# Bias product of the mixture of experts as a split product over 48 rows, its gates rounded and split before the product

### What is the reference?

```python
gatew = (jax.nn.one_hot(topk_idx, E, dtype=xf.dtype) * topk_w[..., None]).sum(1)
y = jnp.zeros_like(xf)
for e in range(E):
    h = jax.nn.silu(xf @ w1[e].T + b1[e]) * (xf @ w3[e].T + b3[e])
    y = y + gatew[:, e:e + 1] * (h @ w2[e].T + b2[e])
hs = jax.nn.silu(xf @ sw1.T + sb1) * (xf @ sw3.T + sb3)
y = y + hs @ sw2.T + sb2
```

### Which lines change?

The bias product becomes an fp32r product over 48 rows: the weights hold the rounded biases twice and their low part once, the gates the high part, the low part and the high part again. ScalarE makes an extra rounded copy of each turned block of gates, GpSimd subtracts it to get the low part, and SyncE stores both parts to DRAM (`store_parts`) beside the full gates. `rows_of` reads 32 rows and then 16 rows in place of 16, it is issued after the third pair of spread gates of a tile in place of before the first, and ScalarE rounds the 48 rows in the third unit of a tile (`round_rows`) before TensorE may use them. VectorE's preparation of the biases has two more small instructions.

```diff
+B2_PARTS = 3
+        b2_c = sb("b2_c", [B2_PARTS * E, P])
+        b2_w = sb("b2_w", [B2_PARTS * E, P], F32R)
+        gate_parts = nc.dram_tensor("gate_parts", (NF, 2, E, TILE), F32).ap()
+        rows_r = [sb(f"rows_r{k}", [B2_PARTS * E, TILE], F32R) for k in range(2)]
+        expert_rows = [room(6 * T + k * TILE, TILE)[0:B2_PARTS * E, :] for k in range(2)]
...
+            def store_parts(t):
+
+                k = [t in tiles for tiles in TURNS].index(True)
+                if t == TURNS[k][0]:
+                    sp.wait_ge(s("gates_lo"), k + 1)
+                    for j, tile in enumerate(TURNS[k]):
+                        at = slice(j * CH * E, (j + 1) * CH * E)
+                        for part, turned in enumerate((turned_hi[k][:].bitcast(F32), turned_lo[k])):
+                            sp.dma_start(gate_parts[tile, part].rearrange("e (c k) -> c e k", c=CH),
+                                         turned[at, :]).then_inc(s(f"rows_stored{k}"), 16)
+
             def rows_of(t):
 
                 k = [t in tiles for tiles in TURNS].index(True)
-                sp.wait_ge(s(f"rows_stored{k}"), 16 * len(TURNS[k]))
-                ge(sp, s("down_done"), UNITS * (t - 2) + 1)
-                sp.dma_start(expert_rows[t % 2], gate_rows[t]).then_inc(s(f"rows_in{t % 2}"), 16)
+                sp.wait_ge(s(f"rows_stored{k}"), 3 * 16 * len(TURNS[k]))
+                ge(sp, s("rows_hi"), t - 1)
+                to = expert_rows[t % 2]
+                sp.dma_start(to[0:2 * E, :], gate_parts[t].rearrange("a e n -> (a e) n")).then_inc(s(f"rows_in{t % 2}"), 16)
+                sp.dma_start(to[2 * E:, :], gate_parts[t, 0]).then_inc(s(f"rows_in{t % 2}"), 16)
...
-                if u == 0:
+                spread_gates(n)
+                if u == 1:
+                    store_parts(t)
+                if u == 2:
                     rows_of(t)
-                spread_gates(n)
...
+            def gates_low(k):
+                n = CH * E * len(TURNS[k])
+                pl.tensor_tensor(turned_lo[k][0:n, :], turned_gates[k][0:n, :], turned_hi[k][0:n, :].bitcast(F32),
+                                 ALU.subtract).then_inc(s("gates_lo"), 1)
+
+            for k in range(FIRST_TURNS):
+                pool.wait_ge(s("first_turned"), k + 1)
+                gates_low(k)
...
+                        a.activation(turned_hi[k][0:n, :], bank[0:n, 2 + k, 0:P], ACT.Copy)
                         a.activation(turned_gates[k][0:n, :], bank[0:n, 2 + k, 0:P], ACT.Copy).then_inc(s("first_turned"), 1)
...
+            def round_rows(t):
+                k = t % 2
+                act.wait_ge(s(f"rows_in{k}"), 2 * 16 * (t // 2 + 1))
+                ge(act, s("down_done"), UNITS * (t - 2) + 1)
+                a.activation(rows_r[k][:], expert_rows[k], ACT.Copy).then_inc(s("rows_hi"), 1)
...
+                if u == LAG - 1 and t < NF:
+                    round_rows(t)
...
-                    pe.wait_ge(s(f"rows_in{k}"), 16 * (t // 2 + 1))
-                    mm(to, b2_c[:], expert_rows[k], start=False, stop=False)
+                    pe.wait_ge(s("rows_hi"), t + 1)
+                    mm(to, b2_w[:], rows_r[k][:], start=False, stop=False)
...
-                v_.tensor_scalar(b2_c[:], b2_raw[0:E, :], wmean[0:E, 51:52], None, ALU.add).then_inc(s("b2_done"), 1)
+                link(v_.tensor_scalar(b2_c[:], b2_raw[rows, :], wmean[rows, 51:52], None, ALU.add))
+                link(v_.tensor_copy(b2_w[:], b2_c[:]))
+                v_.tensor_tensor(b2_w[low, :], b2_c[low, :], b2_w[low, :].bitcast(F32), ALU.subtract).then_inc(s("b2_done"), 1)
```

More of the change, by code:

```diff
@@ L192, in stack_model @@
         decay1 = sb("decay1", [NS, 1])
-        b2_c = sb("b2_c", [E, P])
+        b2_c = sb("b2_c", [B2_PARTS * E, P])
+        b2_w = sb("b2_w", [B2_PARTS * E, P], F32R)
         wmean = sb("wmean", [P, 64])
@@ L263, in stack_model @@
         gate_rows = nc.dram_tensor("gate_rows", (NF, E, TILE), F32).ap()
-        expert_rows = [room(6 * T + k * TILE, TILE)[0:E, :] for k in range(2)]
+        gate_parts = nc.dram_tensor("gate_parts", (NF, 2, E, TILE), F32).ap()
+        turned_hi = [sb(f"turned_hi{k}", [P, P], F32R) for k in range(len(TURNS))]
+        turned_lo = [room(at, P) for at in (4 * T + 6 * P, 4 * T + 7 * P, *(5 * T + TILE + i * P for i in range(4)))]
+        rows_r = [sb(f"rows_r{k}", [B2_PARTS * E, TILE], F32R) for k in range(2)]
+        expert_rows = [room(6 * T + k * TILE, TILE)[0:B2_PARTS * E, :] for k in range(2)]
         SLOTS = 4
@@ L510, in _ @@
                     sp.dma_start(x1[:, T:], io["token_x"][:, T:]).then_inc(s("foreign_in"), 16)
-                    sp.dma_start(b2_raw[0:E, :], io["b2"]).then_inc(s("b2_in"), 16)
+                    sp.dma_start(b2_raw[0:B2_PARTS * E, :], io["b2"]).then_inc(s("b2_in"), 16)
                     sp.dma_start(w_l1[:], io["w_l1"]).then_inc(s("l1_w_in"), 16)
@@ L541, in spread_gates @@
                     sp.wait_ge(*((s("window_ps"), summed_to(CH * (NF - 1))) if n == 0 else (s("xo_done"), CH * NF)))
+                if u == 0:
+                    k = [t in tiles for tiles in TURNS].index(True)
+                    sp.wait_ge(s(f"rows_stored{k}"), 16 * len(TURNS[k]))
                 sem, _ = slot_in(n)
@@ L705, in _ @@
                     low(v)
+                for k in range(FIRST_TURNS, len(TURNS)):
+                    if v == unit_of("turn_gates", k) + 1:
+                        pool.wait_ge(s("spare_read"), reads_before(step_of["turn_gates", k], SPARE) + 1)
+                        gates_low(k)
                 if v == unit_of("o", NO - 1) + 3:
@@ L974, in beside @@
                         n = CH * E * len(TURNS[k])
+                        a.activation(turned_hi[k][0:n, :], side_bank("turn_gates", k)[0:n, 0:P], ACT.Copy)
                         a.activation(turned_gates[k][0:n, :], side_bank("turn_gates", k)[0:n, 0:P], ACT.Copy).then_inc(
@@ L1818, in centre_down_bias @@
                 dve.wait_ge(s("b2_in"), 16)
-                link(v_.reduce_sum(wmean[0:E, 50:51], b2_raw[0:E, :], axis=AX))
-                link(v_.tensor_scalar(wmean[0:E, 51:52], wmean[0:E, 50:51], -1.0 / P, None, ALU.mult))
-                v_.tensor_scalar(b2_c[:], b2_raw[0:E, :], wmean[0:E, 51:52], None, ALU.add).then_inc(s("b2_done"), 1)
+                rows, low = slice(0, B2_PARTS * E), slice(2 * E, B2_PARTS * E)
+                link(v_.reduce_sum(wmean[rows, 50:51], b2_raw[rows, :], axis=AX))
+                link(v_.tensor_scalar(wmean[rows, 51:52], wmean[rows, 50:51], -1.0 / P, None, ALU.mult))
+                link(v_.tensor_scalar(b2_c[:], b2_raw[rows, :], wmean[rows, 51:52], None, ALU.add))
+                link(v_.tensor_copy(b2_w[:], b2_c[:]))
+                v_.tensor_tensor(b2_w[low, :], b2_c[low, :], b2_w[low, :].bitcast(F32), ALU.subtract).then_inc(s("b2_done"), 1)
             def ternary_sums(part):
@@ L2366 @@
         "w_moe": np.ascontiguousarray(np.concatenate([up("w1"), up("w3"), down.reshape(P, -1)], 1)),
-        "b2": np.ascontiguousarray(ffn("b2")),
+        "b2": np.ascontiguousarray(np.concatenate([ffn("b2")] * B2_PARTS)),
         "tern_w": np.ascontiguousarray(np.concatenate(
```

### What does the profiler show before the change?

The page is one execution under the profiler, slowest core; times in us unless marked ns, Lnnn a source line. Parts: engine busy times, 40 slices in busy tenths (PEclk is TensorE's granted clock), DMA queues, the critical chain, the costliest instruction groups (busy, mean ns, idle before and its releaser), DMA issues.

```text
span 502.2 us, 6637 instructions; the slowest of 8 cores (500.0 to 502.2 us)
## 1 busy us (share of the span) xinstructions
PE 461.5 (92%) x1952; PEld 311.8 (62%) x1952; DVE 391.5 (78%) x625; ACT 250.9 (50%) x440; POOL 325.0 (65%) x317
## 2 busy tenths in 40 slices
PE   7698899999999998999999999988989869999896
PEld 5465555656464644556777777766765547867675
DVE  2879777889888989879988697768689984877443
ACT  1544344343453534246556556444546424557996
POOL 2869998889798979306757758684746735675000
PEclk9989999999999999999999999999899998999999
DMA  8720101010100000034322142231212212220001
GB/s 216 260 75 1 43 1 43 0 44 0 42 15 28 1 1 0 0 103 142 104 89 92 57 127 98 80 93 46 83 63 65 89 42 75 79 86 0 1 1 42
DMA packets 15638, 30.45 MB, mean 61 GB/s; under 512 B 3028, under 2 KB 4452, under 8 KB 15348
## 3 DMA queue, kind: packets, MB, share of 16 engines
q1 hardware_dynamic: 15044, 29.72, 18.9%
q10 hardware_dynamic: 432, 0.28, 0.3%
q0 software_dynamic: 128, 0.04, 0.0%
HBM read 29.21 MB, written 0.82 MB: 60 GB/s over the span
## 4 chain that ended last, share of the span: by engine, by line
PE 57%; DVE 24%; issue 7%; ACT 5%; POOL 4%; DMA 1%; DVEq 0%; POOLq 0%; ACTq 0%
PE bank L1264 12%; PE bank L1449 6%; PE bank L1451 5%; PE bank L1450 5%; PE bank L1293 4%; DVE work L2024 3%; DVE work L2031 3%; PE bank L1186 3%; PE bank L1169 2%; POOL h_lo L691 2%; PE bank L1290 2%; DVE work L2129 2%; DVE work L1771 2%; PE bank L1218 1%; PE bank L1329 1%
## 5 line engine op out<-in xcount | busy, mean ns | idle before, releaser
L691 POOL TENSOR_TENSOR h_lo<-work,h_hi 128x512 fp32r<-128x512 f32 x81 | 105.8, 1309 | 94.1 <-ACT h_hi L942 83.1
L1029 ACT ACTIVATE bank<-bank,vec 128x512 f32<-128x512 f32 x72 | 47.2, 656 | 64.9 <-PE bank L1451 64.9
L1449 PE MATMUL bank<-t_hi,w_lo 128*128 128x512 f32 x162 | 70.8, 437 | 1.2 <-DVE work L2024 0.9
L942 ACT ACTIVATE h_hi<-work 128x512 fp32r<-128x512 f32 x81 | 50.8, 627 | 31.1 <-DVE work L2031 27.1
L1451 PE MATMUL bank<-t_hi,w_hi 128*128 128x512 f32 x162 | 65.2, 402 | 0.0
L1450 PE MATMUL bank<-t_lo,w_hi 128*128 128x512 f32 x162 | 64.8, 400 | 0.0
L593 POOL TENSOR_TENSOR x<-work 128x1024 f32<-128x1024 f32 x28 | 54.9, 1961 | 13.4 <-issue 12.2
L2031 DVE TENSOR_TENSOR work<-work,bank 128x512 f32<-128x512 f32 x72 | 49.5, 687 | 3.3 <-ACT bank L1029 0.9
L593 POOL TENSOR_TENSOR work<-work 128x1024 f32<-128x1024 f32 x21 | 40.6, 1948 | 10.6 <-ACT work L761 5.3
L1449 PEld LDWEIGHTS bank<-t_hi,w_lo 128*128 128x128 f32 x162 | 31.3, 193 | 13.7 <-issue 3.1
L2024 DVE SCALAR_TENSOR_TENSOR work<-bank,vec,single_b 128x512 f32<-128x512 f32 x36 | 27.0, 750 | 14.7 <-PE bank L1451 10.8
(11 more groups left out here) (340 smaller groups left out, 1050.3 us busy)
## 6 DMA issues: line engine op xcount, KB each, us to landing
single_b<-gate_rows SPq DMA_DIRECT2D x72, 128.0 KB, 3.0
prod_b<-gate_rows SPq DMA_DIRECT2D x72, 128.0 KB, 2.9
xT<-in_keys_x SPq DMA_DIRECT2D x8, 512.0 KB, 3.8
x<-in_token_x SPq DMA_DIRECT2D x1, 1792.0 KB, 10.4
x<-in_w_moe SPq DMA_DIRECT2D x1, 1728.0 KB, 14.6
x<-in_token_x SPq DMA_DIRECT2D x1, 512.0 KB, 10.2
tern_w<-in_tern_w SPq DMA_DIRECT2D x1, 512.0 KB, 3.8
out<-work SPq DMA_DIRECT2D x4, 128.0 KB, 1.7
```

Source lines behind the costliest of these rows:

```text
L691: pl.tensor_tensor(h_lo[v % DEEP][:], hid[v % DEEP], h_hi[v % DEEP][:].bitcast(F32), ALU.subtract).then_inc(s("h_lo_done"), 1)
L942: a.activation(h_hi[v % DEEP][:], hid[v % DEEP], ACT.Copy).then_inc(s("h_hi_done"), 1)
L1029: a.activation(gate_bank(v), gate_bank(v), ACT.Silu, bias=vcol("b1", u)).then_inc(s("silu_done"), 1)
L1449: mm(to, w_lo[:, blk, :], hi, start=start, stop=False)
```

### How long did it take before?

| what | us |
|---|---|
| median of 3 runs | 505.24 (505.02 to 554.09) |
| profiled execution, its own time | 504.36 |
| span of its slowest core | 502.2 |
| PE busy in the span | 461.5 (92%) |
| DVE busy | 391.5 (78%) |
| POOL busy | 325.0 (65%) |
| ACT busy | 250.9 (50%) |
| gates broadcast from `gate_rows`, issue to landing | 3.0 (`single_b`), 2.9 (`prod_b`) |

### What did the forecast say?

The prediction took TensorE to set the pace for most tiles of the expert units, with VectorE's loop deciding in later stretches. It summed 505.2 - 6.3 + 2.0 to about 501 us, predicting 501.0 us, between 497.0 and 505.5.

### Did it help?

The edit hardly moved the run time (+0.44%).

The changed kernel takes 508.12 us in the median of 9 runs (505.91 to 527.68), the kernel before 505.24 us in 9 runs beside it. In some executions the cores of one die or of both run at a lower granted clock and take some per cent longer; such runs are left out of every ratio and comparison here, and cores with a granted clock under 0.96 out of every mean over cores. The ratio is 1.0044, with a 95% interval of 1.0024 to 1.0065: slower by 0.2% to 0.65%, where 0.8% faster was forecast. The profiled execution took 509.15 us, its slowest core (core 7) 507.3 us, the others 500.0 to 506.2 us.

The account below looks back on a forecast made before the run.

Parts of the forecast that it names:

- One fp32r product takes the place of the fp32 one, independent of its 48 rows: Each tile's bias product: 0.23 us in place of 1.05 us, saving 0.8 us, whether 48 rows or 16.
- late start: Product behind each tile's fp32 bias product starts after 0.44 us, not 0.23 us; with it the saving reaches 1.0 us.
- TensorE sets the pace for most tiles, six of nine count in full and three at a third: Expert units: of 7 to 9 us TensorE time, six tiles return 5.4 us and three 0.9 us, 6.3 us in all.
- VectorE, ScalarE and GpSimd have room: Expert units, early 25 us stretch: TensorE is busy all the time at full clock, these three engines are not.
- The additions cost 2.0 us: Small instructions perhaps 0.5 us, first tile's late rows 1 to 1.5 us, fourth tile perhaps 0.5 us; ScalarE's rounding mostly idle time.
- The strongest way to the other side is the queue, with ScalarE's wait in order: Queue waits for stored parts, hands over spread gates late; five blocks at 2 us cost 10 us, ending about 509 us.

Follow-up runs that it names:

- the cheap product alone: Kernel before, fp32 bias product replaced by an fp32r product over 48 rows already there, experts' bias left out, no other new work: 506.3 us in each of two runs.

### Why was the prediction wrong?

**The main cause.** The change saves TensorE 0.63 us in each of nine tiles, 5.7 us, and all of it is lost again as long as GpSimd's subtraction of 1.3 us stands in each unit of the loop (the 81 units of experts, from the first silu to the last). With an fp32r product over 48 rows put in alone, on operands that are there already and with none of the other work, the kernel took 506.3 us beside 504.7 to 506.5 us, with a loop of 230.5 us against 230.4 us. With GpSimd's subtraction cut from 512 to 8 columns, the same exchange of products shortened the loop from 213.1 to 207.8 us, and from 211.6 to 206.7 us on cores that were at the full clock throughout: 86% of the saving or more came through. The subtraction is thus what turns the gain into nothing.

**How it is lost.** It comes back as waits of TensorE. With the cheap product alone its idle time in the loop rose from 11.8 to 16.4 us, 4.6 of the 5.7 us: waits that VectorE ended from 3.8 to 6.0 us, waits that GpSimd ended from 3.3 to 5.0 us, and those of ScalarE from 0.6 to 1.4 us. GpSimd's are the products that spread inverse roots and wait for the small steps that refine them, which stand in GpSimd's order between the subtractions; with the subtraction cut they are gone (0 us with either product). On VectorE operations became longer. The earlier down product brings the hidden values and GpSimd's subtraction about 0.6 us forward, and some of VectorE's side operations, which had fallen between two subtractions, fall beside one. VectorE's operations together take 3.3 us more in the loop with the cheap product alone (192.3 to 195.6 us).

The changed kernel lost most in tile 5, 31.3 us before and 33.2 us after in the mean. Most of that stands on four cores, with 34.3 to 34.7 us; the other four took 31.6 to 32.0 us, no more than the longest of the kernel before (30.4 to 32.0 us). On one of the four (core 2) the timeline of VectorE before has

```profile
361.58 0.22 DVE L1890 TENSOR_TENSOR late_gates<-logits,late_gates 128x64 f32<-128x64 f32 x1
361.84 0.49 DVE L2038 TENSOR_SCALAR work<-tern_w,gam 128x512 f32<-128x512 f32 x1
365.00 0.41 DVE L1892 SCALAR_TENSOR_TENSOR late_gates<-late_gates 128x64 f32<-128x64 f32 x1
365.44 0.49 DVE L2040 TENSOR_SCALAR work<-tern_w,gam 128x512 f32<-128x512 f32 x1
```

and after the change, for the same four operations on the same core, with GpSimd's two operations beside the first two,

```profile
357.81 1.35 POOL L690 TENSOR_TENSOR t_lo<-x,t_hi 128x512 fp32r<-128x512 f32 x1
358.04 1.20 DVE L1940 TENSOR_TENSOR late_gates<-logits,late_gates 128x64 f32<-128x64 f32 x1
359.12 1.27 POOL L724 TENSOR_TENSOR h_lo<-work,h_hi 128x512 fp32r<-128x512 f32 x1
359.27 1.41 DVE L2088 TENSOR_SCALAR work<-tern_w,gam 128x512 f32<-128x512 f32 x1
...
363.36 0.98 DVE L1942 SCALAR_TENSOR_TENSOR late_gates<-late_gates 128x64 f32<-128x64 f32 x1
364.38 1.42 DVE L2090 TENSOR_SCALAR work<-tern_w,gam 128x512 f32<-128x512 f32 x1
```

1.61 us have become 5.01 us. This core had come to this place 2.9 us earlier than before, and TensorE had to wait for VectorE there. The lead is not the product's saving: at the start of tile 5 it was 0.7 us, less than the 0.9 us by which the loop had begun earlier on this core, and the rest arose in the first units of the tile, where the kernel before was at half clock and the changed kernel was not:

```profile
350.30:353.70 3.40, 3.40 (x9) 2.61 (x9) 1.39 (x6) 1.49 (x4) 0.94 (x2) 0.50 0.35 86
```

```profile
350.30:353.70 3.40, 3.40 (x16) 2.49 (x14) 2.23 (x6) 3.32 (x8) 1.82 (x4) 1.00 0.35 99
```

TensorE's product of the next layer's input, before and after:

```profile
371.61 1.10 PE L1541 MATMUL bank<-work,in_ws 128*128 128x512 f32 x2 [1.43 <-DVEq L2216]
```

```profile
371.44 2.02 PE L1588 MATMUL bank<-work,in_ws 128*128 128x512 f32 x2 [3.14 <-DVEq L2266]
```

It starts at nearly the same time, 371.4 against 371.6 us. But the wait is 3.14 us and not 1.43 us, and behind it the product takes 2.02 us in place of 1.10 us: from 371.5 to 378.3 us this core was granted half the clock (1.2 in place of 2.4 GHz), as the stretch of the changed kernel shows against the one before.

```profile
371.50:378.30 6.80, 6.69 (x30) 4.95 (x30) 6.14 (x11) 3.61 (x6) 2.61 (x2) 1.00 0.17 40
```

```profile
371.50:378.30 6.80, 6.80 (x18) 5.07 (x19) 6.06 (x14) 2.42 (x4) 1.80 (x2) 0.50 0.11 39
```

The silu of the next tile then starts at 376.5 us, where it was at 374.3 us before: 2.9 us ahead has become 2.2 us behind. All four cores with a tile 5 over 34 us were at half clock for 6.8 us from about 372 us on; the runs do not part what the longer waits and what the clock behind them cost there. Over the whole loop the clock is not the main thing, though: with the cheap product alone the time at half clock was 12.2 us against 11.9 us, and the saving was gone all the same.

**The steps of the prediction, one by one.**

- "One fp32r product takes the place of the fp32 one, independent of its 48 rows": right. The term was mis-sized: 0.8 to 1.0 us were expected for each tile, 0.63 us was measured (1.05 to 0.42 us from start to start). The new product took 0.42 us and not the 0.23 us of a product in the steady sequence, and the product behind it took 0.34 us in both kernels, so the "late start" gave nothing back. That made 5.7 us out of 7 to 9 us.
- "TensorE sets the pace for most tiles, six of nine count in full and three at a third" (6.3 us): this is the step that failed, as nothing of the saving reached the end. It was read from a stretch in which TensorE was busy 25 of 25 us. Busy TensorE is no proof that its time is what ends last, with VectorE busy 20 of the same 25 us and GpSimd 17. With GpSimd's operations made short, the kernel before fell from 505.7 to 489.3 us without any change to TensorE's work. The page of the kernel before had the signs: VectorE with 24% of the chain of waits, GpSimd's subtraction in it with a line of its own (2%), and its row with 1.3 us in each of 81 units:

```profile
PE 57%; DVE 24%; issue 7%; ACT 5%; POOL 4%; DMA 1%; DVEq 0%; POOLq 0%; ACTq 0%
L691 POOL TENSOR_TENSOR h_lo<-work,h_hi 128x512 fp32r<-128x512 f32 x81 | 105.8, 1309 | 94.1 <-ACT h_hi L942 83.1
```

- "VectorE, ScalarE and GpSimd have room": wrong in the way that mattered. VectorE has idle time, but the length of its small operations depends on where they fall: 0.16 or 1.13 us for one column. And GpSimd's time was not free, as the fall to 489.3 us shows.
- "The additions cost 2.0 us": too much. With the new work and the old product the mean span of a core was 501.9 us, 0.5 us over the kernel before. Of the 2.0 us, 1 to 1.5 us were put on the rows of the first tile, which were to arrive at 230.5 us; on core 2 their reads were issued at 224.5 and 224.9 us and took at most 2.5 us to land, and on the slowest core ScalarE waited 0.2 us for them. Tile 0 grew only from 20.0 to 20.1 us in the mean, and was 20.1 us with the cheap product alone as well.
- "The strongest way to the other side is the queue, with ScalarE's wait in order" (five blocks at 2 us, about 509 us): not borne out, though the measured 508.1 us lies close to it. Without the stores of parts the mean span of a core was 503.1 us and with ScalarE's rounding cut to 8 columns 502.9 us, neither less than the changed kernel's 502.7 us.

**What stays open.** The product alone is neutral and the new work alone costs 0.5 us, but together they take 1.2 us more for each core (502.7 against 501.5 us). The other 0.7 us is not assigned. The changed kernel spent 14.9 us of the loop at half clock against 11.9 us. With GpSimd's subtraction cut, tile 5 took 27.4 us on cores at the full clock and 28.9 us on cores with 3.4 us at half clock, so 3.0 us more of it could cost 1.3 us (an estimate from these rows). But in the kernel before the two cores with the most half clock in the loop, 15.1 and 17.1 us, had the shortest loops, 229.2 and 229.3 us against 231.1 us with 10.2 us, so such a stretch can also fall where it costs little. No run took that apart.

The cores also spread more: the slowest core of a run took 504.1 to 507.3 us, in the kernel before 502.1 to 504.3 us. The device time is that of the slowest core, and so it moved by more than the mean. In the profiled execution the slowest core was 3.1 us late at the first silu already, behind 6.8 us at half clock from about 25 us on, which no core of the kernel before had in its profiled execution; whether the changed kernel has such a start more often, and why, is open.

The waits that GpSimd ended account for 1.7 us of the lost time and those that VectorE ended for 2.1 us. How much of the latter is VectorE's held operations (3.3 us of its time) the runs do not say, as the cut subtraction takes all of it away at once.

### What carries over to other kernels?

Before counting a saving on a busy engine, follow the loop once around and ask which result that engine would wait for if it came earlier; a busy share near 100% in a loop of four engines in lockstep does not answer that. Where GpSimd runs long elementwise operations in each step, VectorE's operations on SBUF alone are as long as the timing makes them; compare the minimum and the maximum of the same operation in the trace to see how much hangs on it. Take the interfering operation away in one experiment with and without the change: that shows whether a gain is absent or hidden.

### What did the runs show of the hardware that was not expected?

- A VectorE tensor_tensor on 128x1 with both inputs in SBUF took 0.16 us with no GpSimd operation beside it and 1.13 to 1.17 us beside a GpSimd tensor_tensor of 1.3 us; a tensor_scalar on 128x512 (SBUF to SBUF) took 0.49 us and 1.41 us. VectorE's two large operations of each unit, which read one input from PSUM, did not change: in the kernel before all 72 of the first kind took 0.74 to 0.75 us on core 0 wherever they fell:

```profile
L2024 DVE SCALAR_TENSOR_TENSOR work<-bank,vec,single_b x36: 737/751/752, 224.4 to 451.5; 128x512 f32<-128x512 f32 x36
L2024 DVE SCALAR_TENSOR_TENSOR work<-bank,vec,prod_b x36: 737/751/752, 229.2 to 455.0; 128x512 f32<-128x512 f32 x36
```

- The 5.7 us that left TensorE's queue changed the end of the kernel by nothing, while 78 shorter operations on GpSimd, an engine busy 65% of the span, changed it by 16 us (505.7 to 489.3 us).
- TensorE's granted clock fell to half in stretches at different places on different cores of one execution of one program: in tile 5 of the changed kernel for 6.8 us from about 372 us on four cores (tile 5 in 34.3 to 34.7 us) and elsewhere on the other four (31.6 to 32.0 us). A mean over eight cores is then a mean of two cases, and has to be read core by core.
